# Last row group of a graph attention kernel: mean from two extra matmul columns, variance from ScalarE's sums of squares

## What was changed

The combined projection gets two more columns (`SUM_COLS`), both the sum of its 512 columns, made by VectorE from PSUM and split into high and low. The last group's first part is now the right half of the columns with these two (258 wide), its second part the left half. ScalarE's two seeds also add up their columns, and a third ScalarE operation seeds the two sum columns with the total. After the first part ScalarE takes the negative mean from the sum column, then the sum of squared differences of either half (`Square` with the mean as bias and an accumulated output), then a square root; VectorE takes the reciprocal. The last group no longer uses VectorE's statistics or GpSimd's power. Group 2 is normalised by VectorE instead of ScalarE. The diff, without the declarations of semaphores:

```diff
...
 WHOLE, HALVES = slice(0, D), (slice(0, D // 2), slice(D // 2, D))
-OUT_PARTS = [(0, WHOLE, 7), (1, WHOLE, 4), (2, WHOLE, 6), (3, HALVES[0], 5), (3, HALVES[1], 0)]
+SUM_COLS = 2
+WIDE = D + SUM_COLS
+FIRST_COLS, FIRST_BANK, SECOND_BANK = slice(D // 2, WIDE), 5, 0
+SEED_COLS = slice(0, D // 2)
+SUM_AT = slice(D // 2, D // 2 + SUM_COLS)
+OUT_PARTS = [(0, WHOLE, 7, WHOLE), (1, WHOLE, 4, WHOLE), (2, WHOLE, 6, WHOLE),
+             (3, FIRST_COLS, FIRST_BANK, slice(0, D // 2 + SUM_COLS)), (3, HALVES[0], SECOND_BANK, SEED_COLS)]
 STATS, EPS_TUPLE = 6, 3
-STAT_WIDTH = 2 * STATS + EPS_TUPLE
 SEEDED_PART = 3
-EPS_AT = (STATS, STATS, STATS, 2 * STATS)
 WVM_SPLITS = {3: 0, 5: 1, 12: 2, 13: 3}
...
         bk_scaled, bq_bk = sb("bk_scaled", [C]), sb("bq_bk", [C])
         bq_bk_sum = sb("bq_bk_sum", [1])
         rsum, rinv = sb("rsum", [G]), sb("rinv", [G])
-        stats, mean_var = sb("stats", [G, STAT_WIDTH]), sb("mean_var", [G, 2])
+        stats, mean_var = sb("stats", [G - 1, STATS + EPS_TUPLE]), sb("mean_var", [G - 1, 2])
         minus_half, rs, shift = (sb(n, [G]) for n in ("minus_half", "rs", "shift"))
+        wvm_sum = sb("wvm_sum", [C])
+        seed_sums, square_sums = sb("seed_sums", [2]), sb("square_sums", [2])
+        minus_mean, last_eps = sb("minus_mean", [1]), sb("last_eps", [1])
+        var_first, std, spare_std = sb("var_first", [1]), sb("std", [1]), sb("spare_std", [1])
         raw = [sb(f"raw{k}", [PIECES, W]) for k in range(SLOTS)]
...
         lo = [sb(f"lo{k}", [PIECES, W], F32R) for k in range(SLOTS)]
         mag = sb("mag", [MAGS, PAIR, ROWS])
         top_rows = mag[:, 0, 0]
+        squares = mag[:, 1, 0, HALVES[0]]
         with ExitStack() as score_phase:
...
             maxima = sb("maxima", [PAIR, ROWS], F32, score_phase)
             r_rows = sb("r_rows", [ROWS], F32, score_phase)
         o_h, o_l = sb("o_h", [C, ROWS], F32R), sb("o_l", [C, ROWS], F32R)
-        wvm_h, wvm_l = sb("wvm_h", [C, D], F32R), sb("wvm_l", [C, D], F32R)
+        wvm_h, wvm_l = sb("wvm_h", [C, WIDE], F32R), sb("wvm_l", [C, WIDE], F32R)
         sums = sb("sums", [PAIR, ROWS])
         bm_row = sb("bm_row", [D])
...
             for item in range(NB + 2 * START, ITEMS):
                 load_block(item)
             for g in range(G - 1):
-                sp.wait_ge(normed, g + 1)
+                if g < G - 2:
+                    sp.wait_ge(normed, g + 1)
+                else:
+                    sp.wait_ge(normed_by_dve, 1)
                 sp.dma_start(out_t[:, g], y[:, g]).then_inc(out_stored, 16)
             sp.wait_ge(scaled, 1)
             sp.wait_ge(last_scaled, 1)
...
-            for k, (g, out_cols, to) in enumerate(OUT_PARTS):
+            pe.wait_ge(wvm_summed, 3)
+            for k, (g, out_cols, to, at) in enumerate(OUT_PARTS):
                 if k >= SEEDED_PART:
                     pe.wait_ge(out_seeded, k - SEEDED_PART + 1)
                 for d in range(C):
                     if k == 0:
                         pe.wait_ge(o_lo, d + 1)
-                    mm = times(bank[:, to, out_cols], (o_h[:, d, cols(g)], o_l[:, d, cols(g)]),
+                    mm = times(bank[:, to, at], (o_h[:, d, cols(g)], o_l[:, d, cols(g)]),
                                (wvm_h[:, d, out_cols], wvm_l[:, d, out_cols]), d == 0 and k < SEEDED_PART,
                                d == C - 1)
                 mm.then_inc(projected, 1)
...
             def split_wvm(i):
                 act.wait_ge(wvm_done, i + 1)
-                act.activation(wvm_h[:, i], bank[:, WVM_BANKS[i]], ACT.Copy).then_inc(wvm_hi, 1)
+                act.activation(wvm_h[:, i, WHOLE], bank[:, WVM_BANKS[i]], ACT.Copy).then_inc(wvm_hi, 1)
             exp(0)
             split_p(0)
...
             act.wait_ge(xb_done, G)
             act.wait_ge(wvm_lo, C)
+            act.wait_ge(wvm_summed, 1)
             act.wait_ge(o_lo, 1)
-            for k in range(SEEDED_PART, len(OUT_PARTS)):
-
-                g, c, to = OUT_PARTS[k]
-                act.activation(bank[:, to, c], y[:, g, c], ACT.Copy, scale=rsum[:, g:g + 1]).then_inc(out_seeded, 1)
-
-            for g in range(G - 1):
+            last = slice(G - 1, G)
+            act.activation(bank[:, FIRST_BANK, SEED_COLS], y[:, G - 1, HALVES[1]], ACT.Copy, scale=rsum[:, last],
+                           accum_out=seed_sums[:, 0:1]).then_inc(seed_summed, 1)
+            act.activation(bank[:, SECOND_BANK, SEED_COLS], y[:, G - 1, HALVES[0]], ACT.Copy, scale=rsum[:, last],
+                           accum_out=seed_sums[:, 1:2]).then_inc(seed_summed, 1)
+            act.wait_ge(seed_summed, 2)
+            act.activation(bank[:, FIRST_BANK, SUM_AT], seed_sums[:, 0:1].broadcast_to([P, SUM_COLS]), ACT.Identity,
+                           bias=seed_sums[:, 1:2]).then_inc(out_seeded, 2)
+            act.activation(spare_std[:], rsum[:, 0:1], ACT.Sqrt)
+
+            for g in range(G - 2):
                 act.wait_ge(shift_ready, g + 1)
                 act.activation(y[:, g], y[:, g], ACT.Identity, bias=shift[:, g:g + 1],
                                scale=rs[:, g:g + 1]).then_inc(normed, 1)
+
+
+            act.wait_ge(projected, SEEDED_PART + 1)
+            act.activation(minus_mean[:], bank[:, FIRST_BANK, D // 2:D // 2 + 1], ACT.Copy,
+                           scale=-1.0 / D).then_inc(mean_ready, 1)
+            act.wait_ge(mean_ready, 1)
+            act.activation(squares, bank[:, FIRST_BANK, SEED_COLS], ACT.Square, bias=minus_mean[:, 0:1],
+                           accum_out=square_sums[:, 0:1]).then_inc(squared, 1)
+            act.wait_ge(squared, 1)
+            act.wait_ge(eps_set, 1 + G)
+            act.activation(var_first[:], square_sums[:, 0:1], ACT.Identity, bias=last_eps[:, 0:1],
+                           scale=1.0 / D).then_inc(var_first_done, 1)
+            act.wait_ge(projected, SEEDED_PART + 2)
+            act.activation(squares, bank[:, SECOND_BANK, SEED_COLS], ACT.Square, bias=minus_mean[:, 0:1],
+                           accum_out=square_sums[:, 1:2]).then_inc(squared, 1)
+            act.wait_ge(var_first_done, 1)
+            act.wait_ge(squared, 2)
+            act.activation(std[:], square_sums[:, 1:2], ACT.Sqrt, bias=var_first[:, 0:1],
+                           scale=1.0 / D).then_inc(last_std, 1)
             act.wait_ge(centred, 1)
-            act.wait_ge(root_done, G)
+            act.wait_ge(last_root, 1)
             act.activation(y[:, G - 1, HALVES[1]], y[:, G - 1, HALVES[1]], ACT.Copy,
-                           scale=rs[:, G - 1:G]).then_inc(last_scaled, 1)
+                           scale=rs[:, last]).then_inc(last_scaled, 1)
         @block.gpsimd
         def _(pool):
...
             pool.wait_ge(summed, len(VALUE_UNITS) - 1)
             pool.partition_all_reduce(row_sum, sums[:, 0], P, ADD_PARTITIONS).then_inc(row_sums, 1)
             pool.wait_ge(half_set, 1)
-            for g in range(G):
+            for g in range(G - 1):
                 one = slice(g, g + 1)
                 pool.wait_ge(var_ready, g + 1)
                 pool.tensor_tensor(rs[:, one], mean_var[:, g, 1:2], minus_half[:, one], ALU.pow).then_inc(root_done, 1)
-                if g < G - 1:
+                if g < G - 2:
                     pool.wait_ge(root_done, g + 1)
                     pool.tensor_scalar(shift[:, one], mean_var[:, g, 0:1], rs[:, one], -1.0, ALU.mult,
                                        ALU.mult).then_inc(shift_ready, 1)
...
             def split_wvm(i):
                 dve.wait_ge(wvm_hi, i + 1)
-                minus_hi(wvm_l[:, i], bank[:, WVM_BANKS[i]], wvm_h[:, i]).then_inc(wvm_lo, 1)
+                minus_hi(wvm_l[:, i, WHOLE], bank[:, WVM_BANKS[i]], wvm_h[:, i, WHOLE]).then_inc(wvm_lo, 1)
             for h in range(BLOCK_PAIRS):
                 split_pieces(WM, h)
...
             dve.memset(stats[:], 0.0).then_inc(eps_set, 1)
             dve.wait_ge(eps_set, 1)
             for g in range(G - 1):
-                dve.memset(stats[:, g, EPS_AT[g] + EPS_TUPLE - 1:EPS_AT[g] + EPS_TUPLE], EPS * D).then_inc(eps_set, 1)
+                dve.memset(stats[:, g, STATS + EPS_TUPLE - 1:STATS + EPS_TUPLE], EPS * D).then_inc(eps_set, 1)
             dve.wait_ge(summed, len(VALUE_UNITS) - 2)
             dve.tensor_tensor(sums[:, 0], sums[:, 0], sums[:, 1], ALU.add).then_inc(summed, 1)
+            dve.wait_ge(wvm_done, C)
+            dve.tensor_reduce(wvm_sum[:], bank[:, WVM_BANKS[0]:WVM_BANKS[0] + C], AX.X, ALU.add).then_inc(wvm_summed, 1)
+            dve.wait_ge(wvm_summed, 1)
+            wide_sum = wvm_sum[:].unsqueeze(2).broadcast_to([P, C, SUM_COLS])
+            dve.tensor_copy(wvm_h[:, :, D:WIDE], wide_sum).then_inc(wvm_summed, 1)
+            dve.wait_ge(wvm_summed, 2)
+            minus_hi(wvm_l[:, :, D:WIDE], wide_sum, wvm_h[:, :, D:WIDE]).then_inc(wvm_summed, 1)
             dve.wait_ge(row_sums, 1)
             dve.wait_ge(ident_in_sem, 16)
             row_sum_g = row_sum.rearrange("p (g k) -> p g k", k=P)
...
```

(58 more changed lines are left out.)

## The program it belongs to

```python
q = x @ Wq.T + bq
k = key @ Wk.T + bk
v = value @ Wv.T + bv
scores = (q @ k.T) / N ** 0.5 * adj
scores = where(abs(scores) < 1e-5, -1e9, scores)
h = softmax(scores) @ v @ Wm.T + bm
z = x + h
out = (z - mean(z)) / sqrt(var(z) + 1e-5)     # by row, over D
```

## Where the time went without the edit

| what | value |
|---|---|
| time, median of 3 runs | 230.56 us (230.36 to 230.94) |
| span of the profiled execution, slowest core | 229.0 us |
| spans of the 8 cores | 227.8 to 229.0 us |
| TensorE matmul busy | 222.6 us, 97% of the span |
| VectorE busy | 193.5 us, 85% |
| ScalarE busy | 118.7 us, 52% |
| GpSimd busy | 20.4 us, 9% |

### Profiler output for the unedited kernel

One profiled execution on the slowest core, in us unless ns is written; L12 is line 12 of the kernel. 1 busy time (PEld: TensorE's weight loads), 2 busy tenths in 40 slices (PEclk: granted clock), 3 DMA queues, 4 the chain that ended last, 5 costly groups with the idle time before them and its releaser, 6 DMA issues.

```text
span 229.0 us, 2557 instructions; the slowest of 8 cores (227.8 to 229.0 us)
## 1 busy us (share of the span) xinstructions
PE 222.6 (97%) x994; PEld 184.4 (80%) x994; DVE 193.5 (85%) x214; ACT 118.7 (52%) x135; POOL 20.4 (9%) x16
## 2 busy tenths in 40 slices
PE   8799999999999999999999999999999999999992
PEld 7588888888888888888888888888888888888881
DVE  3589989797099999998899999999999999843763
ACT  2359696553156765763324865655555566310422
POOL 0002300000000000000003006600000000005022
PEclk9999999999999999999999999999999999999999
DMA  7899974006999685773501943414150000000013
GB/s 175 269 327 342 325 248 163 0 3 173 279 312 323 215 284 175 258 218 152 183 0 25 277 138 112 139 44 122 66 183 0 0 3 0 0 0 0 3 46 137
DMA packets 10285, 32.74 MB, mean 143 GB/s; under 512 B 801, under 2 KB 929, under 8 KB 8226
## 3 DMA queue, kind: packets, MB, share of 16 engines
q1 hardware_dynamic: 10274, 32.58, 44.6%
HBM read 31.53 MB, written 1.05 MB: 142 GB/s over the span
## 4 chain that ended last, share of the span: by engine, by line
PE 93%; DMA 3%; DVE 1%; issue 1%; ACT 0%; POOL 0%; SPq 0%; POOLq 0%; ACTq 0%
PE bank L268 29%; PE bank L267 29%; PE bank L269 29%; DMA xw_s<-xw_in 3%; PE bank L284 1%; PE bank L292 1%; PE bank L288 1%; PE bank L402 0%; PE bank L399 0%; PE bank L406 0%; SPq L232 0%; DVE y L845 0%; DVE stats L853 0%; POOLq L90 0%; POOL rs L582 0%
## 5 line engine op out<-in xcount | busy, mean ns | idle before, releaser
L267 PE MATMUL bank<-qp_h,hi 128*128 128x512 f32 x128 | 49.8, 389 | 0.0
L268 PE MATMUL bank<-qp_l,hi 128*128 128x512 f32 x128 | 49.8, 389 | 0.0
L269 PE MATMUL bank<-qp_h,lo 128*128 128x512 f32 x128 | 49.8, 389 | 0.0
L267 PE MATMUL bank<-p_h,hi 128*128 128x512 f32 x124 | 48.2, 389 | 0.0
L268 PE MATMUL bank<-p_l,hi 128*128 128x512 f32 x124 | 48.2, 389 | 0.0
L269 PE MATMUL bank<-p_h,lo 128*128 128x512 f32 x124 | 48.2, 389 | 0.0
L595 DVE TENSOR_TENSOR lo<-raw,hi 128x1024 fp32r<-128x1024 f32 x34 | 41.9, 1240 | 0.1
L443 ACT ACTIVATE hi<-raw 128x1024 fp32r<-128x1024 f32 x34 | 35.4, 1046 | 6.1 <-DMA raw<-keyT_in 6.1
L508 ACT ACTIVATE mag<-t_s 128x1024 f32<-128x1024 f32 (+1 forms) x17 | 17.2, 1012 | 33.3 <-DVE t_s L700 33.3
L524 ACT ACTIVATE p_h<-t_s 128x1024 fp32r<-128x1024 f32 (+1 forms) x17 | 17.2, 1010 | 32.7 <-PE bank L269 32.6
L700 DVE TENSOR_TENSOR t_s<-bank,adj_s 128x1024 f32<-128x1024 f32 (+1 forms) x17 | 19.6, 1156 | 10.9 <-DMA adj_s<-adj_in 7.4
(11 more groups left out here) (101 smaller groups left out, 249.6 us busy)
## 6 DMA issues: line engine op xcount, KB each, us to landing
raw<-keyT_in SPq DMA_DIRECT2D x8, 1024.0 KB, 10.7
adj_s<-adj_in SPq DMA_DIRECT2D x8, 1024.0 KB, 8.8
raw<-value_in SPq DMA_DIRECT2D x8, 1024.0 KB, 6.4
xw_s<-xw_in SPq DMA_DIRECT2D x2, 512.0 KB, 8.9
wk_s<-Wk_in SPq DMA_DIRECT2D x4, 256.0 KB, 9.4
raw<-WmT_in SPq DMA_DIRECT2D x1, 1024.0 KB, 16.9
raw<-Wv_in SPq DMA_DIRECT2D x1, 1024.0 KB, 8.7
y<-x_in SPq DMA_DIRECT2D x1, 1024.0 KB, 7.0
```

What stands on the lines that cost most here:

```text
L267: pe.matmul(dst, ah, bh, start=start, stop=False, skip_group_check=True)
L268: pe.matmul(dst, ah, bl, start=False, stop=False, skip_group_check=True)
L269: return pe.matmul(dst, al, bh, start=False, stop=stop, skip_group_check=True)
```

## Timing with the edit

Run time stayed within half a per cent, up by 0.39%.

| kernel | time, us | ratio to before |
|---|---|---|
| before | 230.56 (230.36 to 230.94, 5 runs) | |
| after | 231.63 (231.35 to 231.72, 5 runs) | 1.0039, 95% interval 1.0028 to 1.0051 |

The change makes the kernel slower: the medians differ by 1.07 us, and the ratio stands for 0.9 us. Each experiment has one time, and one of them none, so they are read by the durations of their stages, which in one kernel repeat to 0.02 us from core to core (but for the scores on a single core of one experiment, 87.16 us).

A forecast was written before the change was run, and what follows sets the result against it. The prediction took the tail behind the last matmul to bound the kernel; a tail gain of 0.15 to 0.35 us, other additions mostly hidden, gave about 0.25 us off 230.56, so 230.3 us, range 229.8 to 230.9.

The forecast's parts named there:

- What the change adds elsewhere is mostly hidden: Ahead of the tail: column sum and two tiny operations, 3.1 us, fit VectorE's 3.36 us idle; ScalarE's extras come early.
- Two more columns in twelve matmuls cost about 0.01 us: Output projection on TensorE: widening twelve matmuls by the two sum columns adds about 0.01 us.
- The tail becomes shorter by 0.15 to 0.35 us: From TensorE's release to last scaling: 1.35 us becomes 1.0, gaining 0.35, or 0.15 if Square's accumulated output costs 0.2.
- The end follows the last scaling at a fixed distance: Kernel's end: the store and the end follow VectorE's last scaling at a fixed distance.
- The strongest way to a slower end: ScalarE's short operations and accumulator reads cost 0.3 us each more, running past the last matmul; end near 231.4 us.

## Review

### Why the prediction was wrong

The prediction gave 230.3 us, 0.25 below the kernel before, with a range up to 230.9; the kernel took 231.63.

The main cause: the change makes the tiles of the combined projection 32 bytes larger each, which moves the exponentials p and the matrix wm, two operands that TensorE streams, 64 bytes against the tiles ahead of them, from which it loads its weights. The stages that stream p and wm then run slower, 0.85 us over the 87.04 us of the value stage and 0.13 over the 10.88 us of the product of the projections. The kernel before with nothing added but an unused tile of 64 bytes at that place took 231.68 us and showed the same two stages, 87.89 and 11.01 us; the changed kernel with p and wm put back to a multiple of 512 bytes from the weights' tiles showed 87.04 and 10.88 again.

Point by point:

- *What the change adds elsewhere is mostly hidden* was the step that failed. Its listed terms held: the sum over 2,048 columns took 2.29 us where at most 2.7 was allowed, with its two small operations it ended 0.75 us before GpSimd's row sums came, and the table load of 1.28 us was out of the way. But the list held only instructions. A larger tile moves what lies behind it, and the prediction put the 384 untouched matmuls of the value stage, and the 48 of the product of the projections, at no cost without a reason. That term was 0.85 + 0.13 = 0.98 us.
- *Two more columns in twelve matmuls cost about 0.01 us.* This missed too: the output projection became 0.17 us longer, all of it in the matmuls of groups 0 to 2 (8.34 us from the first matmul to the last group's first, against 8.16), which do not touch the two columns. The kernel before with rows of wvm 514 wide and no summed columns took the same 11.36 us for this stage, so the place of the rows costs it.
- *The tail becomes shorter by 0.15 to 0.35 us* was right: 1.18 us from TensorE's release to the last scaling instead of 1.35, a gain of 0.17. The parts were sized differently: the accumulated output of Square is an instruction of its own (0.19 us, of which 0.10 overlap with Square), and the square root over one column took 0.29 us, not 0.2. (The straight line through ScalarE's two widths, 472 ns for 256 columns and 815 for 512, gives 0.13 for one column.) The hand-over to the square root took 0.10 us instead of 0.05. That the gain still fell into the range is in part luck: the 0.2 that was guessed for the accumulated output alone covers these misses as well. The Trainium skill (page "ScalarE: Activation LUTs", section "What ACT_TABLE_LOAD costs") states about 280 ns plus the elements for an operation whose bias is a column of SBUF and 186 ns with immediate operands; the trace has 0.29 and 0.17 us for one element, about that.
- *The end follows the last scaling at a fixed distance* held up to the store: it is issued 0.64 us after that scaling starts in both kernels (225.96 to 226.60, 226.46 to 227.10). From there to the end of the span the cores take 2.35 to 2.57 us.
- *The strongest way to a slower end*, ScalarE's short operations running past the last matmul, did not happen: the first half's variance was ready 0.31 us before the last matmul released ScalarE. That the kernel came out near the 231.4 us named for it is chance.

So 0.98 + 0.17 lost in front, 0.17 gained in the tail: 0.98 net by the traces, 1.07 by the medians. Even with p and wm put back, the tail's gain is about used up by the rows of wvm. With those rows 544 wide, which puts p and wm back but leaves the output projection at 11.36 us, the changed kernel took 230.34 us, against 230.55 and 230.64 for the kernel before beside it: one time, too few to call it faster.

### What to carry to other kernels

A change of a tile's size is a change of every address behind it: before a loss is put down to the new instructions, compare the length of the stages that the change doesn't touch, and compare the tiles' addresses. In this kernel it was safe to keep streamed tiles and the tiles of their weights a multiple of 512 bytes apart; a tile that needs a few more columns is followed by a gap that restores that distance. The gap doesn't help the stage that streams the widened tile itself, which stayed at 11.36 us. An experiment that adds only an unused tile to the old kernel tells an effect of addresses from one of work.

### What the runs showed of the hardware that was not expected

- The rate of fp32r matmuls of 512 columns changed with the distance, modulo 512 bytes, between the streamed tile and the tiles ahead of it, the weights' tiles among them: in the value stage 87.04 us at 0, 87.89 at 64 and 89.60 at 128. Over its 384 matmuls that is 0, 2.2 and 6.7 ns for each on average. Moving all these tiles together changed nothing. Other distances were not run in this stage.
- The loss isn't spread evenly. At 64 bytes the matmuls that stream the high part of p have 394 and 392 ns instead of 389, and those that stream the low part 388, though both parts lie at the same distance; at 128 bytes all have 395. So the distance alone doesn't tell which matmul pays, and why is open.
- The Trainium skill (page "SBUF — State Buffer", section "A bandwidth-pool intuition that's wrong (but worth ruling out)") tells of a second, independent read port for the weight loads. If that meant that streaming and weight loads never delay one another, these distances would make no difference; they do, and the measurement decides. That the two reads collide could explain it, but no run watched the reads themselves.
- Rows of wvm, the combined projection, at 2,056 and at 2,176 bytes made the output projection equally long, 11.36 us against 11.19 at 2,048. Why it took as long with rows of 2,176 bytes, of which the first lies at distance 0, is open. With only an unused tile of 64 bytes behind wvm, which leaves wvm and its weights where they were, it still took 11.24 us, 0.05 more in its first ten matmuls, right behind the slower value stage: it looks as if the loss outlasted the tiles that bring it, but no run was made for that.
